# Router on raw rows with centred weights, group scaling on two engines, last cross probabilities in pairs

### What does this kernel compute?

```python
def _layernorm(x, axis=-1, eps=1e-05):
    m = jnp.mean(x, axis=axis, keepdims=True)
    v = jnp.var(x, axis=axis, keepdims=True)
    return (x - m) / jnp.sqrt(v + eps)

# differential attention, its end
diff = a1 - lam * a2
out = jnp.einsum('bhts,bhsd->bhtd', diff, v).transpose(0, 2, 1, 3)
mean = jnp.mean(out, axis=(1, 3), keepdims=True)
var = jnp.var(out, axis=(1, 3), keepdims=True)
out = (out - mean) * jax.lax.rsqrt(var + EPS)
out = out * gn_w.reshape(1, 1, H, 2 * DH) + gn_b.reshape(1, 1, H, 2 * DH)
return (out.reshape(B, T, 2 * H * DH) * (1.0 - LAMBDA_INIT)) @ Wo

# attention to the context: softmax(q k) v on X1 and X2 of shape (n, 256, 512)
attn = jax.nn.softmax(jnp.einsum('nqd,nkd->nqk', q, k), axis=-1)

# experts
logits = x @ router_w.T
probs = jax.nn.softmax(logits, axis=-1)
wts, idx = jax.lax.top_k(probs, K)
wts = wts / jnp.sum(wts, axis=-1, keepdims=True)
y = einsum(silu(xg @ w1) * (xg @ v1), w2)      # per expert, up to 64 tokens

x = x + attention(_layernorm(x))
x = x + context_attention(_layernorm(x), ctx_2048)
x = x + experts(_layernorm(x))
```

### What does the change do?

Four things are changed.

- The router's weights are centred once, in round 0: their mean over the features is made by five small products, copied by ScalarE and subtracted by VectorE. TensorE then transposes the raw rows `x1` as soon as their statistics are measured, and the factor `rstd` is put into the softmax: VectorE multiplies the negated maximum by it, and ScalarE's exponential takes it as its scale. VectorE still writes the normalised rows, which the experts need: after the router's maxima, but in round B, where `last` holds, at the old place. The transposes of one block of tokens fill one bank, where before a bank held two chunks of both blocks.
- In round B the transposes of stage 4 come before the output products.
- VectorE scales four of the eight units of the group norm, ScalarE the four others.
- In round B the context attention's probabilities are divided in two pairs, the first pair as soon as its exponentials are done and VectorE has found the minima of the others. In the other rounds the place stays, with two reciprocals for one.

The load of the next `x1` waits for the transposes too. The semaphore count of stage 3 before the middle of the round is as before.

```diff
@@ turn_names: round 0 has two more products
+    if stages == (1, 2):
+        sums[0] = ["cpw", "cmw"]
@@ sync
                     sp.wait_ge(normed[1], 2 * TT * b)
                     alone(sp)
+                    bank, turn = turns["rT1"]
+                    sp.wait_ge(full[bank], turn)
+                    alone(sp)
                 sp.dma_start(x1[:, :, :], rows_of(x, b)).then_inc(x1_load, 16)
@@ scalar
             def route(t):
                 act.wait_ge(rmax_in, (r - 2) * TT + (t + 1))
-                bank, _ = sums[f"route{t}"]
+                bank, k = sums[f"route{t}"][0], 2 * TT + t
                 nc.scalar.activation(pexp[:, t, :], psum[:, bank, 0:EXPERTS], ACT.Exp, bias=rnm[:, t:t + 1],
-                                     scale=1.0, accum_out=rden1[:, t:t + 1]).then_inc(free[bank], 1)
+                                     scale=rstd[:, k:k + 1], accum_out=rden1[:, t:t + 1]).then_inc(free[bank], 1)
+
+            def group_scale():
+
+                act.wait_ge(step[3], (r - 1) * STEPS[3] + 3)
+                for j in range(UNITS // 2, UNITS):
+                    ins = nc.scalar.activation(oT[:, j, :], oT[:, j, :], ACT.Identity, bias=gb[:, j:j + 1], scale=ga[:, j:j + 1])
+                ins.then_inc(gdone[1], 1)
...
+                if rd.key == 0:
+                    ps, freed = filled(act, sums, "cpw")
+                    nc.scalar.copy(part_sum[:, 0, 0:EXPERTS], ps[:, 0:EXPERTS]).then_inc(freed, 1)
                 if s4:
-                    halves(turns, "rT0", rT[:, 0:2, :])
-                    halves(turns, "rT1", rT[:, 2:4, :])
+                    for t in range(TT):
+                        halves(turns, f"rT{t}", rT[:, :, t * P:(t + 1) * P])
+                if s3 and last:
+                    group_scale()
                 if s3:
                     halves(sums, "vx0", vx[:, 0:2, :])
+                if s3 and not last:
+                    group_scale()
                 if s4:
                     route(0)
                     route(1)
@@ vector
+            def normal_result():
+
+                if not isinstance(r, int) or r > 2:
+                    dve.wait_ge(row_done, (r - 2) * 16)
+                for t in range(TT):
+                    normalise(1, TT + t, x1[:, t, :], row[:, t, 0:D], r - 2)
+
+            def normal_weights(n):
+
+                emptied(dve, sums, f"x{2 * n + 1}")
+                after(3, vec.reciprocal(rdenx[:, 2 * n:2 * n + 2], denx[:, 2 * n:2 * n + 2]))
+                for q in (2 * n, 2 * n + 1):
+                    vec.tensor_scalar(pr[:, q, :], pr[:, q, :], rdenx[:, q:q + 1], None, ALU.mult).then_inc(xnorm, 1)
...
-                if s4:
-                    if not isinstance(r, int) or r > 2:
-                        dve.wait_ge(row_done, (r - 2) * 16)
-                    for t in range(TT):
-                        normalise(1, TT + t, x1[:, t, :], row[:, t, 0:D], r - 2)
+                if s4 and last:
+                    normal_result()
...
+                if rd.key == 0:
+                    ps, freed = filled(dve, sums, "cmw")
+                    mean = ps[:, 0:EXPERTS].unsqueeze(1).broadcast_to([P, KC, EXPERTS])
+                    vec.tensor_tensor(wr_sb[:, :, :], wr_sb[:, :, :], mean, ALU.subtract).then_inc(freed, 1)
...
-                    for j in range(UNITS):
+                    for j in range(UNITS // 2):
                         ins = vec.tensor_scalar(oT[:, j, :], oT[:, j, :], ga[:, j:j + 1], gb[:, j:j + 1], ALU.mult, ALU.add)
-                    ins.then_inc(gdone, 1)
+                    ins.then_inc(gdone[0], 1)
...
                         after(4, vec.tensor_reduce(rmx[:, t:t + 1], ps[:, 0:EXPERTS], AX.X, ALU.max))
-                        vec.tensor_scalar(rnm[:, t:t + 1], rmx[:, t:t + 1], -1.0, None, ALU.mult).then_inc(rmax_in, 1)
+                        dve.wait_ge(rooted[1], (r - 2) * (2 * TT) + (TT + t + 1))
+                        alone(dve)
+                        vec.scalar_tensor_tensor(out=rnm[:, t:t + 1], in0=rmx[:, t:t + 1], scalar=-1.0, in1=rstd[:, k:k + 1],
+                                                 op0=ALU.mult, op1=ALU.mult).then_inc(rmax_in, 1)
+                    if not last:
+                        normal_result()
...
+            if last:
+                normal_weights(0)
             unit(6)
+            if s3 and not last:
+                normal_weights(0)
             if s3:
-                emptied(dve, sums, "x3")
-                after(3, vec.reciprocal(rdenx[:, :], denx[:, :]))
-                for q in range(4):
-                    vec.tensor_scalar(pr[:, q, :], pr[:, q, :], rdenx[:, q:q + 1], None, ALU.mult).then_inc(xnorm, 1)
+                normal_weights(1)
@@ tensor
+            def turn_result():
+                for t in range(TT):
+                    pe.wait_ge(measured[1], (r - 2) * (2 * TT) + (TT + t + 1))
+                    alone(pe)
+                    turn(f"rT{t}", [x1[:, t, c * P:(c + 1) * P] for c in range(KC)])
+
+            def scaled():
                 for n in range(2):
-                    turn(f"{name}{n}", [src[:, t, c * P:(c + 1) * P] for c in (2 * n, 2 * n + 1) for t in range(TT)])
+                    pe.wait_ge(gdone[n], r)
+                    alone(pe)
...
             last = s3 and not s1 and not s2
+            if s4:
+                turn_result()
             if last:
-                pe.wait_ge(gdone, r)
+                scaled()
                 output(0)
                 output(1)
-            if s4:
-                pe.wait_ge(normed[1], (r - 1) * (2 * TT))
-                turn_chunks("rT", row)
+            if rd.key == 0:
+                pe.wait_ge(later_in, 16 * 3)
+                ps, done = begin(pe, sums, "cpw")
+                alone(pe)
+                for c in range(KC):
+                    ins = nc.tensor.matmul(ps[c * DH:(c + 1) * DH, 0:EXPERTS], average[:, :], wr_sb[:, c, :],
+                                           start=True, stop=True, skip_group_check=True)
+                ins.then_inc(done, 1)
+                emptied(pe, sums, "cpw")
+                product("cmw", [[(spread[:, :], part_sum[:, 0, 0:EXPERTS])]], EXPERTS)
...
             if s3 and not last:
-                pe.wait_ge(gdone, r)
+                scaled()
                 output(0)
```

More of the change, by code:

```diff
@@ L36 @@
 MASKED = 1e30
-STEPS = [0, 0, 10, 4, 9]
+STEPS = [0, 0, 10, 5, 9]
 HALFWAY = [0, 0, 2, 3, 9]
@@ L248, in attention @@
     share_in, shared, diff_in = sem("share_in"), sem("shared"), sem("diff_in")
-    gstat, gdev_in, groot, gdone = sem("gstat"), sem("gdev_in"), sem("groot"), sem("gdone")
+    gstat, gdev_in, groot, gdone = sem("gstat"), sem("gdev_in"), sem("groot"), [sem("gdone_first"), sem("gdone_later")]
     xmax, xnorm = sem("xmax"), sem("xnorm")
@@ L557, in weights @@
                         context_weights(q)
+            last = s3 and not s1 and not s2
             if "a" in part:
@@ L577, in body @@
                 return
-            last = s3 and not s1 and not s2
             unit(2, None if last else gap2)
@@ L864, in first_half @@
                     for t in range(TT):
+                        k = 2 * TT + t
                         ps, _ = filled(dve, sums, f"route{t}")
                         after(4, vec.tensor_reduce(rmx[:, t:t + 1], ps[:, 0:EXPERTS], AX.X, ALU.max))
-                        vec.tensor_scalar(rnm[:, t:t + 1], rmx[:, t:t + 1], -1.0, None, ALU.mult).then_inc(rmax_in, 1)
+                        dve.wait_ge(rooted[1], (r - 2) * (2 * TT) + (TT + t + 1))
[4 more added lines that the diff above has]
+                        normal_result()
                 if s2:
@@ L1066, in late @@
                     turn_difference(s - 1)
-            def turn_chunks(name, src):
+            def turn_result():
[4 more added lines that the diff above has]
+            def scaled():
                 for n in range(2):
-                    turn(f"{name}{n}", [src[:, t, c * P:(c + 1) * P] for c in (2 * n, 2 * n + 1) for t in range(TT)])
+                    pe.wait_ge(gdone[n], r)
+                    alone(pe)
             visit(0)
@@ L1099, in body @@
                 if rd.first(3):
-                    pe.wait_ge(later_in, 16 * 3)
+                    emptied(pe, ROUNDS[0].at(0)[1], "cmw")
+                    alone(pe)
                 pe.wait_ge(ctx_in, r * 16)
```

### What does the profiler show before the change?

How to read it: one execution, slowest core, us unless ns; L and a number is a source line. 1 busy time by engine, 2 the same in 40 slices (tenths; PEclk the granted TensorE clock), 3 DMA queues, 4 the chain that set the end, 5 groups by cost and what they waited for, 6 DMA issues and landing times. The chain is left out here.

```text
span 1826.7 us, 30796 instructions
## 1 busy us (share of the span) xinstructions
PE 1697.4 (93%) x9312; PEld 871.8 (48%) x9312; DVE 1318.6 (72%) x3685; ACT 824.4 (45%) x2949; POOL 703.5 (39%) x905
## 2 busy tenths in 40 slices
PE   6789999999999999999999999999999878489996
PEld 2354545454555555555555555555555444233332
DVE  3476778778787878787878788787878774565553
ACT  0454545454545454545454546364645451123221
POOL 2344444444444444343434343444444330124432
PEclk9789999999999999999999999999999989689998
DMA  5000101010101001010101010101010405299996
GB/s 206 22 24 12 47 26 47 24 46 24 46 24 36 35 34 36 34 36 24 47 23 47 23 47 23 47 23 47 23 36 12 192 12 230 99 352 371 376 369 186
DMA packets 47524, 153.87 MB, mean 84 GB/s; under 512 B 3888, under 2 KB 4144, under 8 KB 47216
## 3 DMA queue, kind: packets, MB, share of 16 engines
q1 hardware_dynamic: 40304, 135.41, 19.6%
q0 software_dynamic: 7168, 17.83, 4.2%
HBM read 126.47 MB, written 26.76 MB: 84 GB/s over the span
## 5 line engine op out<-in xcount | busy, mean ns | idle before, releaser
L427 POOL TENSOR_SCALAR ex<-ex,rden 128x128 f32<-128x128 f32 (+1 forms) x512 | 403.9, 805 | 510.1 <-DVE cmul L710 510.1
L485 ACT ACTIVATE ex<-psum,low 128x128 f32<-128x128 f32 (+1 forms) x1024 | 416.5, 421 | 390.6 <-DVE low L701 390.5
L961 PE MATMUL psum<-wqkv_sb,xT 128*128 128x512 f32 x768 | 351.2, 601 | 1.8 <-DVE wqkv_sb L826 1.8
L701 DVE TENSOR_REDUCE low<-psum 128x2 f32<-128x256 f32 (+1 forms) x512 | 259.5, 549 | 54.5 <-PE psum L994 54.5
L961 PE MATMUL psum<-wo_sb,oT 128*128 128x512 f32 x512 | 227.8, 599 | 9.0 <-ACT pexp L525 5.1
L719 DVE SCALAR_TENSOR_TENSOR diff<-ex,cmul 128x128 f32<-128x128 f32 (+1 forms) x512 | 191.2, 435 | 40.1 <-POOL ex L427 40.0
L961 PEld LDWEIGHTS psum<-wqkv_sb,xT 128*128 128x128 f32 x768 | 138.8, 190 | 153.5 <-issue 153.5
L485 ACT ACTIVATION_READ_ACCUMULATOR ex<-psum,low 128x1 f32 x1024 | 210.6, 206 | 0.0
L406 POOL TENSOR_SCALAR ve<-mv 128x1 f32<-128x1 f32 x96 | 21.9, 228 | 375.8 <-DVE mv L660 375.5
L493 ACT COPY diffT<-psum 128x384 f32<-128x384 f32 x256 | 111.2, 494 | 101.3 <-PE psum L971 100.4
L961 PEld LDWEIGHTS psum<-wo_sb,oT 128*128 128x128 f32 x512 | 95.5, 191 | 120.4 <-issue 115.3
(11 more groups left out here) (173 smaller groups left out, 2380.1 us busy)
## 6 DMA issues: line engine op xcount, KB each, us to landing
w_slot<-wexp SPq DMA_DIRECT2D x32, 1536.0 KB, 17.2
w_slot<-wexp SPq DMA_DIRECT2D x32, 768.0 KB, 18.7
table<-row SPq DMA_DIRECT2D x16, 576.0 KB, 2.9
xt<-x SPq DMA_DIRECT2D x16, 512.0 KB, 3.4
xT<-xturn SPq DMA_DIRECT2D x16, 512.0 KB, 3.4
ct<-ctx SPq DMA_DIRECT2D x16, 512.0 KB, 3.3
x<-x SPq DMA_DIRECT2D x16, 512.0 KB, 3.5
out<-x SPq DMA_DIRECT2D x16, 512.0 KB, 2.8
```

Source lines behind the costliest of these rows:

```text
L427: ins = nc.gpsimd.tensor_scalar(ex[:, j % 2, 2 * h, s], ex[:, j % 2, 2 * h, s], rden[:, j % 2, k:k + 1], None, ALU.mult)
L485: ins = nc.scalar.activation(ex[:, j % 2, q, s], psum[:, q, s], ACT.Exp, bias=low[:, j % 2, k:k + 1], scale=-1.0, accum_out=den[:, j % 2, ...
L701: ins = vec.tensor_reduce(low[:, j % 2, at:at + 2], psum[:, 2 * h:2 * h + 2, t * P:P + 2 * t * P], AX.X, ALU.min)
L961: return nc.tensor.matmul(out_, lhsT, rhs, start=start, stop=stop)
```

### How fast was the old version?

| what | value |
|---|---|
| time, median of 3 | 1826.75 us (1825.51 to 1827.24) |
| the profiled execution's own time | 1829.51 us |
| its span in the trace | 1826.7 us |
| TensorE busy (PE) | 1697.4 us, 93% |
| VectorE busy (DVE) | 1318.6 us, 72% |
| ScalarE busy (ACT) | 824.4 us, 45% |
| GpSimd busy (POOL) | 703.5 us, 39% |

### Faster or slower?

Change in run time: -0.18%.

| kernel | median, us | executions | lowest to highest, us |
|---|---|---|---|
| before | 1826.66 | 20 | 1823.12 to 1828.09 |
| changed | 1823.05 | 20 | 1819.73 to 1827.11 |

The ratio is 0.9982, with a 95% interval from 0.9976 to 0.9988: 0.18% faster, 3.3 us of 1826.66 by the ratio and 3.6 us by the medians. The profiled execution has a span of 1821.7 us, where that of before had 1826.7. The two differ by 5.0 us, more than the medians do: the profiled execution of before lay 2.9 us above its median (1829.51 against 1826.66), that of the changed kernel 0.4 us (1823.49 against 1823.05).

What follows compares the result with a forecast made beforehand. TensorE was taken to set the time in the steady rounds, put at zero change. Gains of 1.0 + 0.8 + 2.5 = 4.3 us in the last rounds, less 0.8 us for centring, gave 1822 us, 8 times in 10 between 1817 and 1826.

Steps and rivals of the forecast that it cites:

- a gain of 4.3 us in the last two rounds: Rounds B and B+1, where TensorE waits: 1.0 + 0.8 + 2.5 = 4.3 us saved.
- The main cause: Round B+1: transposes of raw rows shorten a 3.74 us wait by 3 us, less 0.5 us normalisation: 2.5 us.
- the normalisation that VectorE now does between the maxima and the choice: Round B+1: normalising now stands between the router's maxima and the choice, giving back 0.5 us.
- the clock: Last rounds: up to 1.5 us more gained if TensorE, idle for less, keeps its clock.
- The steady rounds: TensorE sets the time and its transposes and products stay the same in number: zero, give or take 2 us.
- ScalarE's four scalings: Steady rounds: about 0.32 us each, 1.3 us for four, fitting ScalarE's 1.77 us idle before the router's exponential.
- strongest way to slower: Scalings take 0.5 us each, output product 0.8 us later in each of thirteen rounds, 10.4 us: 1832 us; slower 0.07.
- 1.0 us from the transposes put ahead of the output products in round B: Round B: 1.04 us of transposes now lie inside the output products' 3.42 us wait for the scaling, saving 1.0 us.
- The pairs of probabilities: Round B: the first pair is ready without the last exponential, saving 0.8 us of a 2.33 us wait.
- The centring in round 0: Round 0: centring the router's weights costs about 0.8 us, once.

### Why was the prediction right in its sum, and wrong in two of its steps?

The forecast was 1822 us in a range from 1817 to 1826, by a gain of 4.3 us in the last two rounds and a cost of 0.8 us in round 0, 3.5 us in all. Measured were 1823.05 us against 1826.66, 3.6 us less, a ratio of 0.9982 (0.9976 to 0.9988). That the two agree so closely is in part luck: round B brought 0.6 us where 1.8 were forecast, round B+1 3.8 us where 2.5 were, and round 1 cost 1.1 us that the sum did not hold.

**The main cause**, forecast as 2.5 us: in the last round, B+1, where nothing but the last sequence's router is left, TensorE no longer waits for the normalised rows. With that wait alone put back, and VectorE's normalisation ahead of the router's maxima again in that round, the kernel took 1827.40 us, a ratio to the kernel before of 1.0002 (0.9993 to 1.0012), so this one wait of one round carries the whole net gain. Its size is 3.8 us, not 2.5, in the profile: 2.96 us because half the transposes are done while the second block's statistics are still being taken and the others follow at once, and 1.25 us because the router's products behind them take 2.40 us and not 3.65, as the granted clock is back at half for less of them; 0.4 us is given back, by the normalisation that VectorE now does between the maxima and the choice, where 0.5 us was forecast. Without the clock that is the 2.5 us of the forecast; the clock had been named, as up to 1.5 us on top, and was not in the sum.

**The steady rounds carry little**, as forecast (zero, give or take 2 us): thirteen of them took 1204.8 us for 1205.3. TensorE is busy for about 98% of them (1081.9 of 1100 us before, 1082.8 after), and relieving VectorE of 26 us did not touch that. The 0.5 us is itself a difference, as far as one profile of each kernel tells: with all eight scalings on VectorE the thirteen rounds took 1203.8 and 1204.0 us in two kernels, so the router's part gives them about 1.4 us and the shared scaling takes about 0.9 us back.

**Wrong: ScalarE's four scalings.** The prediction took half the length of a copy of 512 columns, 0.32 us each and 1.3 us for four, and let them fit in the 1.77 us for which ScalarE was idle. They took 2.07 us, 0.52 us each. In round 1, where no router products lie between, the output products started 1.05 us later than behind VectorE's eight, after a wait of 1.5 us instead of 0.5; in round B, where they were to end about when VectorE's eight had, the output products started 0.4 us later than before. With all eight back on VectorE the kernel had a ratio of 0.9974 (0.9962 to 0.9986) to the kernel before, 1.5 us better than the change as made, with intervals that overlap; its profile has 0.7 us less in round 1, 1.0 us less in the thirteen rounds behind and 0.5 us less in the last two, but 1.4 us more in round B-1, and whether that is the scaling's doing isn't known. So a cost is shown where the waits were read, which the prediction's sum did not hold, and a net cost is likely, not shown. The prediction had named this length as its strongest way to slower, with the router's exponential 0.8 us later in each of thirteen rounds, 10.4 us in all. The length came true and the 10.4 us did not: four times 0.52 us is 0.3 us more than the 1.77 us of idle time, not 0.8 us, and the thirteen rounds lost about 0.9 us together. The Trainium skill, "ScalarE: Activation LUTs", in the section "What ACT_TABLE_LOAD costs", gives an activation a fixed part that grows with each scale or bias read per partition, and 0.83 ns a column on top; an estimate by that page for four such instructions of 256 columns, back to back, is 4 x (186 + 2 x 93 + 213 - 93) ns = 2.0 us, and the trace agrees with 2.07 us. By that page a copy has neither operand, so that halving its length was wrong twice: the fixed part does not halve, and these instructions have more of it. The router's exponential shows the second in this case: with its scale made a per-partition operand beside its bias, the same 64 columns went from 0.31 to 0.40 us.

**Wrong: 1.0 us from the transposes put ahead of the output products in round B.** They did end up inside the wait for the scaling, but the query products behind started 0.35 us later than before, counted from the round's variance product. Their bank is freed by the router's first exponential; that waits for VectorE's first maximum, which stood behind two normalisations for the query products. This chain had been almost as long before the change, and it got 0.3 us longer: about half of that is the later output products (with eight scalings on VectorE and the rest as changed, the query products started 0.2 us late in place of 0.35), and 0.1 us the longer exponential. Before the change the transposes had kept TensorE busy for that time. The new wait was 1.08 us, and the clock fell behind it (0.66 of full from 1538 to 1543 us, against 1.00 before), so that the query products took 5.37 us in place of 3.67. With the first maximum taken between the two normalisations, and nothing else altered, the wait was 0.30 us, the products took 3.67 us, and the ratio to the kernel before was 0.9967 (0.9955 to 0.9979): 2.7 us better than the change as made, with intervals that just touch, and 2.0 us better in the last two rounds of its profile. Even so the query products started only 0.3 us earlier than before the change, so the order alone never gave the 1.0 us.

**The pairs of probabilities**, forecast as 0.8 us: the wait fell from 2.33 to 1.38 us. With the pairs undone it was 2.31 us and the ratio 0.9990 (0.9981 to 0.9998), 1.5 us worse than the whole change, with intervals that overlap; 0.93 us is what the trace shows for the wait, so the term of 0.8 us was right.

**The centring in round 0**, forecast as 0.8 us, cost 0.6 us where it stands: from one group of score products to the mask products behind it took 6.25 us before and 6.88 us after. TensorE had waited 4.59 us there for ScalarE's exponential; now it waits 4.23 us for ScalarE's copy of the partial means, and the small products on both sides of it come on top.

The sum in the profiles: -3.8 (round B+1), -0.6 (round B, where the shorter wait for the pairs, 0.35 us lost ahead of the query products and a slow stretch that moved all meet), +1.1 (round 1), -0.5 (steady rounds) and +0.6 (centring) give -3.2 us, against 3.6 us between the medians. Left out are 1.4 us less in round B-1, whose cause is open, and 0.5 us less in the loads ahead of the centring. With the router's part alone, both other parts undone, the ratio was 0.9984 (0.9975 to 0.9993), that of the whole change within its interval: this fits a gain of the pairs and a cost of the scaling that about cancel. Not explained is 0.4 us of the 1.1 us in round 1, which stays when all eight scalings are on VectorE.

### What carries over to other kernels?

- In a pipeline whose steady rounds keep the main engine busy for 98%, expect little from relieving the others there, and look where it drains: read the last rounds row by row and sum the waits there. One wait of 3.7 us in one round was worth more than 26 us taken off VectorE in all.
- When work is moved into an idle gap, ask what the place that it leaves was covering. Here eight transposes had hidden a chain from maximum to exponential to bank, and 1.08 us of gap came back there.
- Price an instruction that moves to another engine by rows of the same kind and operands on that engine, and look at each round that lacks the work which hides it; and ask what buffer a new reader keeps from being refilled: raw rows read by TensorE hold back the load of the next ones, so that a later place for them cost a wait of 4.2 us.

### What did the runs show of the hardware?

TensorE's clock is not told by the last wait alone. In round B of the changed kernel a wait of 1.08 us stood ahead of products at a granted clock of 0.66 from 1538 to 1543 us; with the pairs undone a wait of 2.31 us in the same round was followed by transposes and products at full speed (1.09 and 1.89 us). In the kernel before, a wait of 2.33 us at that place was followed by the same work in 1.53 and 3.18 us, at 0.66 from 1553 to 1558 us; there no slow stretch had come before it. Ahead of the query products of round B, five kernels waited 1.08 or 1.09 us and took 5.37 us for them; two waited 0.30 and 0.35 us and took 3.67 us. Windows of the changed kernel and then of the kernel before, whose columns are the stretch, its length, the busy time of PE, PEld, DVE, ACT and POOL with instructions, the granted clock, the DMA share and GB/s:

```profile
1538.00:1543.00 5.00, 4.69 (x7) 2.03 (x8) 2.90 (x18) 1.28 (x5) 0.00 (x0) 0.66 0.63 264
...
1553.00:1558.00 5.00, 4.04 (x25) 3.50 (x26) 4.43 (x14) 2.93 (x7) 0.00 (x0) 1.00 0.24 39
```

```profile
1538.00:1543.00 5.00, 4.57 (x15) 1.96 (x14) 3.25 (x20) 2.18 (x6) 0.00 (x0) 1.00 0.71 297
...
1553.00:1558.00 5.00, 5.00 (x24) 4.18 (x21) 4.30 (x13) 1.95 (x4) 0.00 (x0) 0.66 0.00 0
```

So the slow stretch moved from one place to another, at 1.7 us each: 5.37 us for 3.67, and 1.53 + 3.18 us for 1.09 + 1.89. Removing the wait of 2.33 us is not what freed its place, as the kernel with the pairs undone shows. The Trainium skill, "TensorE: Matmul & The Clock Gate", in its Part 1, calls the setting of the clock gate binary, 1.2 or 2.4 GHz; by that, 0.66 is a mean over a stretch that held both, and the rows agree, as the eight transposes and eight products behind them take 1.09 and 1.89 us at 1.00, and their other lengths, 1.53 and 3.18 us, lie between these and their doubles. What decides when it falls was not tried here.
